# Two gated attention and feed-forward layers on 8 cores: fp8 weights loaded from ScalarE's queue and rounded during the first attention, row rounding in wider operations, expanded keys straight from PSUM

## The edit

- SyncE no longer issues `mask1`, `cst` and `wf8`; ScalarE issues these three before its first computation.
- ScalarE scales all four weight chunks: 0 and 1 between the copies of the queries, 2 and 3 after `probs(2)` and `probs(3)`. VectorE runs binade and rounder of chunk 0 between the first two row maxima and of chunks 1, 2 and 3 in the loop at n = 3, 4, 5. GpSimd adds and subtracts chunk 0 and chunk 1 between the divisions, chunks 2 and 3 after them. Clips of chunks 0 and 1 come right behind the attention, 2 and 3 into gaps of the `y` part. `ws` and its sum no longer share a buffer.
- The rows: `y` is rounded without binade and rounder. `yd` is x minus its mean; ScalarE forms |yd * rs| as `ym`, VectorE `ya`, which is yd * rs / 2^20; then max(ym, floor) - ya and max(ym, floor) - that, so that `yu` is rounded. Only the last step runs in halves. The input scale goes into the variance (`lim`). The clip of `y` moves behind the transposes, where it also copies `yqt` out of PSUM (this was ScalarE's).
- `z`: binade and rounder stay in halves, add, subtract and clip become 512 wide.
- The expanded keys `k1b` come from eight activations on ScalarE out of PSUM, instead of one copy on ScalarE and one 128x1024 product on GpSimd. The 14 warm-up matmuls ahead of the transposes of `y` become 8.

```diff
-            load(mask1[:, :], "mask1")
-            load(cst[:, :], "cst")
-            load(wf8[:, :], "wf8")
...
-            warm(14, O)
+            warm(8, O)
...
-                pe.wait_ge(S["yq"], c // 2 + 1)
+                pe.wait_ge(S["yu"], c // 2 + 1)
                 last = pe.transpose(YQT[c // 2][:, :].bitcast(BF16)[:, c % 2 * P:(c % 2 + 1) * P],
-                                    yq[:, c * P:(c + 1) * P], identb[:, :])
+                                    yu[:, c * P:(c + 1) * P], identb[:, :])
...
+            pe.wait_ge(S["wq8"], NCH)
...
+            act.dma_start(cst[:, :], t["cst"]).then_inc(LD["cst"], 16)
+            act.dma_start(mask1[:, :], t["mask1"]).then_inc(LD["mask1"], 16)
+            act.dma_start(wf8[:, :], t["wf8"]).then_inc(LD["wf8"], 16)
...
-                if h == 0:
-                    weight_scale(0)
+                weight_scale(h)
...
             for n in range(2, BANKS):
                 probs(n)
-            weight_scale(2)
-            weight_scale(3)
+                if n < NCH:
+                    weight_scale(n)
...
-            act.activation(k1[:, :], KV1[:, 0:P], ACT.Copy, scale=float(DH1) ** -0.5).then_inc(S["k1"], 1)
+            for k in range(KV):
+                last = act.activation(k1b[:, k, :], KV1[:, 0:P], ACT.Copy, scale=cst[:, KEYS + k:KEYS + k + 1])
+            last.then_inc(S["k1b"], 1)
...
+            act.wait_ge(S["yd"], 1)
+            act.wait_ge(S["rs"], 2)
+            act.activation(ym[:, :], yd[:, :], ACT.Abs, scale=rs[:, 1:2]).then_inc(S["ym"], 1)
...
             row_max(0)
+            weight_rounder(0)
+            row_max(1)
...
-                if n == 4:
-                    weight_binade(0)
-                if n == 5:
-                    weight_rounder(0)
+                if n < BANKS - 2:
+                    weight_rounder(n - 2)
...
-            for c in range(1, NCH):
-                weight_binade(c)
-            for c in range(1, NCH):
-                weight_rounder(c)
+            for c in range(2):
+                weight_clip(c)
...
-            stats(1, x1[:, :])
...
+            stats(1, x1[:, :], EPS, lim[:, L_IN2:L_IN2 + 1], ALU.add, ALU.mult)
+            dve.tensor_scalar(yd[:, :], x1[:, :], mv[:, 1, 0:1], None, ALU.subtract).then_inc(S["yd"], 1)
+            weight_clip(2)
...
+            dve.tensor_scalar(ya[:, :], yd[:, :], rs[:, 1:2], 1.0 / FP8_SHIFT, ALU.mult, ALU.mult).then_inc(S["ya"], 1)
+            dve.wait_ge(S["ya"], 1)
+            dve.wait_ge(S["ym"], 1)
+            dve.scalar_tensor_tensor(out=yt[:, :], in0=ym[:, :], scalar=FP8_FLOOR, in1=ya[:, :], op0=ALU.max,
+                                     op1=ALU.subtract).then_inc(S["yt"], 1)
+            dve.wait_ge(S["yt"], 1)
             for at in halves:
-                normalise(1, ya[:, at], x1[:, at], rsi[:, 0:1], "ya")
+                dve.scalar_tensor_tensor(out=yu[:, at], in0=ym[:, at], scalar=FP8_FLOOR, in1=yt[:, at], op0=ALU.max,
+                                         op1=ALU.subtract).then_inc(S["yu"], 1)
+            weight_clip(3)
+            for h in range(2):
+                dve.wait_ge(S["yqt_mm"], h + 1)
+                clip(yqt[:, 2 * h:2 * h + 2, :],
+                     YQT[h][:, :].bitcast(BF16)[:, 0:HALF].rearrange("p (c i) -> p c i", c=2)).then_inc(S["yqt"], 1)
...
-            z_binade(0)
-            z_rounder(0)
-            z_binade(1)
-            z_add(0)
-            z_rounder(1)
-            z_subtract(0)
-            z_add(1)
-            z_clip(0)
-            z_subtract(1)
-            z_residual(0)
-            z_clip(1)
-            z_residual(1)
+            dve.wait_ge(S["zm"], 2)
+            dve.tensor_tensor(zt[:, :], za[:, :], zm[:, :], ALU.add).then_inc(S["zt"], 1)
+            dve.wait_ge(S["zt"], 1)
+            dve.tensor_tensor(zu[:, :], zt[:, :], zm[:, :], ALU.subtract).then_inc(S["zu"], 1)
+            dve.wait_ge(S["zu"], 1)
+            clip(zq[:, :], zu[:, :]).then_inc(S["zq"], 1)
...
-            pool.wait_ge(LD["wf8"], 16)
-            pool.wait_ge(S["inv"], 3)
-            pool.tensor_scalar(ws[:, DM:2 * DM], wf8[:, DM:2 * DM], inv[:, 1:2], None, ALU.mult)\
-                .then_inc(S["ws_pool"], 1)
+            weight_add(0)
             for n in range(BANKS - 1):
                 norm(n)
+                if n == 0:
+                    weight_round(0)
+                elif n == 2:
+                    weight_add(1)
+                elif n == 4:
+                    weight_round(1)
             half_norm(BANKS - 1)
-            for c in range(NCH):
-                if c < NCH - 1:
-                    weight_add(c)
+            for c in range(2, NCH):
+                weight_add(c)
                 weight_round(c)
-                if c == 1:
-                    root(1)
...
-            pool.wait_ge(S["k1"], 1)
-            pool.tensor_tensor(k1b[:, :, :], k1[:, :].unsqueeze(1).to_broadcast([P, KV, P]),
-                               cst[:, KEYS:KEYS + KV].unsqueeze(2).to_broadcast([P, KV, P]), ALU.mult)\
-                .then_inc(S["k1b"], 1)
+            root(1)
```

More of the change, by code:

```diff
@@ L48 @@
 EXPONENT = 0x7F80
+FP8_SHIFT = 2.0 ** 20
+FP8_FLOOR = FP8_STEP * FP8_LEAST
 BK, BQ, BV, BO, LNW, HEADS, KEYS, GX, GF, S_IN, S_W, S_OUT, BR = 0, 1, 2, 3, 4, 8, 12, 20, 22, 24, 25, 26, 27
@@ L83, in flamingo_block @@
         F_PROD, F_OUT, F_GOUT, F_GUP = range(4)
+        lim = sb("lim", [P, 2])
+        L_IN, L_IN2 = range(2)
         halfm = sb("halfm", [P, 1]); share = sb("share", [P, P]); spare = sb("spare", [P, 1])
@@ L95, in flamingo_block @@
         prob = sb("prob", [P, P_BUFS, BH, P]); probt = sb("probt", [P, 2, BH * P])
[L97 to L101, removed]
+        y0 = sb("y0", [P, DM]); x1 = sb("x1", [P, DM]); yd = sb("yd", [P, DM]); ya = sb("ya", [P, DM]); ym = sb("ym", [P, DM]); yt = sb("yt", [P, DM])
+        yu = sb("yu", [P, DM], BF16); yqt = sb("yqt", [P, NCH, P], BF16)
+        ws = sb("ws", [P, NCH, DM]); wm = sb("wm", [P, NCH, DM], BF16); wt = sb("wt", [P, NCH, DM])
+        wu = sb("wu", [P, NCH, DM], BF16); wq8 = sb("wq8", [P, NCH, DM], BF16)
+        za = sb("za", [P, DM]); zm = sb("zm", [P, DM], BF16); zt = sb("zt", [P, DM])
+        zu = sb("zu", [P, DM], BF16); zq = sb("zq", [P, DM], BF16)
         x2 = sb("x2", [P, DM])
@@ L105, in flamingo_block @@
         q1 = sb("q1", [P, REP, P])
-        rsb = sb("rsb", [P, P]); k1 = sb("k1", [P, P]); k1b = sb("k1b", [P, KV, P]); v1 = sb("v1", [P, KV, SLOT])
+        rsb = sb("rsb", [P, P]); k1b = sb("k1b", [P, KV, P]); v1 = sb("v1", [P, KV, SLOT])
         o1 = sb("o1", [P, REP, P]); x3 = sb("x3", [P, DM])
@@ L114, in flamingo_block @@
         bn = sb("bn", [P, 4, 6]); mv = sb("mv", [P, 4, 2]); ve = sb("ve", [P, 4]); rs = sb("rs", [P, 4])
-        rsi = sb("rsi", [P, 1])
         SC = [bank("SC%d" % i) for i in range(S_BANKS)]
@@ L133, in flamingo_block @@
                                           "wq1", "wo1", "wlow", "wup")}
-        S = {n: sem(n) for n in """warm_set zeroed q0_zero wq1_mean wmean mud wlow_mean wlow_c rsb_mm rsb mrow bn mv ve rs rsi gain inv fac bqs identb erow
-             xln0 k0_mm q0_mm k0 q0_first q0_second v0_mm v0 kv1_mm k1 v1 k1b ws ws_pool wm_e wm ws_t ws_t_last wu wq8 wq1
+        S = {n: sem(n) for n in """warm_set zeroed q0_zero wq1_mean wmean mud wlow_mean wlow_c rsb_mm rsb mrow bn mv ve rs gain inv fac lim bqs identb erow
+             xln0 k0_mm q0_mm k0 q0_first q0_second v0_mm v0 kv1_mm v1 k1b ws wm_e wm wt wu wq8 wq1
              scores nmax probs probs_half prec prec_half norm norm_half probt_mm probt_mm_half probt pv
-             gelu y_mm y0 x1 ya ye ym yt yu yq yqt_mm yqt z_mm za ze zm zt zu zq x2
+             gelu y_mm y0 x1 yd ya ym yt yu yqt_mm yqt z_mm za ze zm zt zu zq x2
              xht_mm xht q1_mm q1 o1 wo_mm x3 xlt_mm xlt lg_mm low_mm lg nml el rl gup ls ls_mm lst up_mm xo out"""
@@ L360, in _ @@
                     pe.wait_ge(S["yqt"], c // 2 + 1)
-                    pe.wait_ge(S["wq8"], c + 1)
                     last = mm(Z[h][:, 0:HALF], yqt[:, c, :], wq8[:, c, h * HALF:(h + 1) * HALF], start=c == 0,
@@ L449, in weight_scale @@
                     act.wait_ge(S["inv"], 3)
-                c = slice(c * DM, (c + 1) * DM)
-                act.activation(ws[:, c], wf8[:, c], ACT.Copy, scale=inv[:, 1:2]).then_inc(S["ws"], 1)
+                act.activation(ws[:, c, :], wf8[:, c * DM:(c + 1) * DM], ACT.Copy, scale=inv[:, 1:2])\
+                    .then_inc(S["ws"], 1)
+            act.dma_start(cst[:, :], t["cst"]).then_inc(LD["cst"], 16)
+            act.dma_start(mask1[:, :], t["mask1"]).then_inc(LD["mask1"], 16)
+            act.dma_start(wf8[:, :], t["wf8"]).then_inc(LD["wf8"], 16)
             act.wait_ge(LD["cst"], 16)
@@ L528, in _, with stats @@
         def _(dve):
-            def stats(n, src, scale=1.0, eps=EPS):
+            def stats(n, src, first=EPS, second=None, op0=ALU.add, op1=ALU.bypass):
                 dve.bn_stats(bn[:, n, :], src).then_inc(S["bn"], 1)
```

(102 more changed lines are left out.)

## What the kernel has to compute

```python
def quantize_fp8(x, scale):
    return jnp.clip(x / scale, -448.0, 448.0).astype(jnp.float8_e4m3fn)

def _L0_ffn_ref(x, w, input_scale, weight_scale, output_scale):
    a = quantize_fp8(x, input_scale).astype(f32) * input_scale
    b = quantize_fp8(w, weight_scale).astype(f32) * weight_scale
    out = jnp.einsum('bsk,nk->bsn', a, b)
    return quantize_fp8(out, output_scale).astype(f32) * output_scale

x = x + tanh(g_xattn[0]) * L0_xattn(layernorm(x), ctx, mask)   # 4 windows x 8 heads, head size 8
x = x + tanh(g_ffn[0])   * L0_ffn(layernorm(x))                # fp8 in, fp8 weights, fp8 out
x = x + tanh(g_xattn[1]) * L1_xattn(layernorm(x), ctx)         # rmsnorm, 32 heads, 8 key heads, head size 16
x = x + tanh(g_ffn[1])   * L1_ffn(layernorm(x))                # 8 experts of rank 16, softmax router
```

## Where the time went without the edit

| what | value |
|---|---|
| time, median of 3 runs | 85.66 us (85.44 to 85.7) |
| profiled execution, slowest core (core 1), first to last instruction | 82.7 us |
| spans of the 8 cores | 79.9 to 82.7 us |
| mean granted clock, die 0 and die 1 | 0.956 and 0.955 |
| PE busy | 70.0 us, 85% of the span |
| VectorE (DVE) busy | 56.7 us, 68% |
| ScalarE (ACT) busy | 39.6 us, 48% |
| GpSimd (POOL) busy | 32.6 us, 39% |

### Profiler output for the unedited kernel

How to read it: one execution, slowest core, us unless ns; L and a number is a source line. 1 busy time by engine, 2 the same in 40 slices (tenths; PEclk the granted TensorE clock), 3 DMA queues, 4 the chain that set the end, 5 groups by cost and what they waited for, 6 DMA issues and landing times.

```text
span 82.7 us, 1313 instructions; the slowest of 8 cores (79.9 to 82.7 us)
## 1 busy us (share of the span) xinstructions
PE 70.0 (85%) x412; PEld 40.0 (48%) x412; DVE 56.7 (68%) x140; ACT 39.6 (48%) x165; POOL 32.6 (39%) x40
## 2 busy tenths in 40 slices
PE   5999992699999989997007998999999999898950
PEld 2325551255547657432005946867555455436630
DVE  4177790776898899969993698265687769335440
ACT  6000209998678979320003823149798981103200
POOL 6120007563756866899900002005568552002000
PEclk9999999956999999999996599999999999999996
DMA  0789999999100000000000000000000000000003
GB/s 20 143 160 301 309 339 380 358 318 307 64 8 0 4 0 0 0 0 0 0 0 0 8 0 0 0 0 0 0 0 0 0 0 8 0 0 0 0 0 127
DMA packets 2167, 5.90 MB, mean 71 GB/s; under 512 B 369, under 2 KB 881, under 8 KB 1778
## 3 DMA queue, kind: packets, MB, share of 16 engines
q1 hardware_dynamic: 2162, 5.84, 23.0%
HBM read 5.57 MB, written 0.26 MB: 71 GB/s over the span
## 4 chain that ended last, share of the span: by engine, by line
PE 55%; DVE 14%; DMA 12%; POOL 6%; ACT 4%; issue 2%; SPq 2%; DVEq 0%; POOLq 0%
DMA wf<-in_wf 12%; PE PT L221 9%; PE SC L208 9%; PE SC L201 6%; PE B L291 5%; PE O L256 4%; DVE ye L543 4%; DVE ya L538 3%; PE A L275 2%; SPq L154 2%; PE O L183 2%; PE B L275 2%; DVE wm L543 2%; PE PT L369 2%; PE SC L183 2%
## 5 line engine op out<-in xcount | busy, mean ns | idle before, releaser
L435 ACT ACTIVATE prob<-SC,nmax 128x128 f32<-128x128 f32 x64 | 22.5, 372 | 5.7 <-DVE nmax L595 5.7
L840 POOL TENSOR_TENSOR prob<-prob,prec 128x512 f32<-128x512 f32 x14 | 14.6, 1046 | 14.5 <-DVE prec L600 14.5
L595 DVE TENSOR_REDUCE nmax<-SC 128x4 f32<-128x512 f32 x16 | 11.0, 689 | 5.1 <-PE SC L208 3.1
L435 ACT ACTIVATION_READ_ACCUMULATOR prob<-SC,nmax 128x1 f32 x64 | 13.4, 210 | 0.0
L201 PE MATMUL SC<-k,q 128*128 128x512 f32 x16 | 9.4, 682 | 2.2 <-ACT prob L435 2.1
L221 PEld LDWEIGHTS PT<-w,prob 128*128 128x128 f32 x56 | 7.1, 149 | 7.2 <-issue 4.9
L606 DVE COPY probt<-PT 128x512 f32<-128x512 f32 x14 | 9.5, 677 | 1.2 <-PE PT L221 0.9
L835 POOL TENSOR_TENSOR rs<-ve,halfm 128x1 f32<-128x1 f32 x4 | 2.6, 661 | 18.7 <-DVE ve L535 18.7
L221 PE MATMUL PT<-w,prob 128*128 128x128 f32 x56 | 9.4, 295 | 0.2 <-POOL prob L840 0.2
L208 PE MATMUL SC<-k1b,q 128*128 128x512 f32 x16 | 8.3, 612 | 0.0
L183 PE MATMUL SC<-warm_src 128*128 128x512 bf16 x20 | 7.5, 541 | 0.9 <-POOL warm_src L864 0.9
(11 more groups left out here) (161 smaller groups left out, 117.4 us busy)
## 6 DMA issues: line engine op xcount, KB each, us to landing
wf<-in_wf SPq DMA_DIRECT2D x1, 1024.0 KB, 9.5
wq<-in_wq SPq DMA_DIRECT2D x1, 1024.0 KB, 12.5
wo<-in_wo SPq DMA_DIRECT2D x1, 1024.0 KB, 14.8
wkv<-in_wkv SPq DMA_DIRECT2D x1, 512.0 KB, 10.3
wlow<-in_wlow SPq DMA_DIRECT2D x1, 272.0 KB, 14.8
x<-in_x SPq DMA_DIRECT2D x1, 256.0 KB, 3.2
ctxn<-in_ctxn SPq DMA_DIRECT2D x1, 256.0 KB, 5.7
maskb<-in_mask SPq DMA_DIRECT2D x1, 256.0 KB, 9.7
```

The costliest lines, as they stand in the source:

```text
L435: last = act.activation(prob[:, n % P_BUFS, h, :], SC[n % S_BANKS][:, h * P:(h + 1) * P], ACT.Exp, bias=nmax[:, n, h:h + 1], accum_out=psu ...
L595: dve.tensor_reduce(nmax[:, n, :], SC[n % S_BANKS][:, :].rearrange("p (h j) -> p h j", h=BH), AX_X, ALU.max, negate=True).then_inc(S["nmax ...
L840: pool.tensor_tensor(at, at, prec[:, n, :].unsqueeze(2).to_broadcast([P, BH, P]), ALU.mult)\
```

## Expected

Bounds: the fp8 weight load up to 12.5 us, then VectorE's rounding of y beside GpSimd from 36 to 44 us. Gains 0.8 + 4.9 = 5.7 us take 85.7 to 80.0 us, range 78.2 to 82.0.

## Timing with the edit

Run time went down by 4.3%.

The changed kernel takes 82.0 us (81.04 to 83.11, 4 runs) against 85.55 us (84.28 to 85.7, 4 runs) of the kernel before: a ratio of 0.9565, 95% interval 0.9468 to 0.9663. The profiled execution (81.43 us) has a span of 79.6 us on its slowest core, core 4; before it was 82.7 us on core 1.

A forecast was written before the change was run, and what follows sets the result against it.

The forecast's parts named there:

- front: Up to the attention's end: earlier fp8 weight load starts exponentials about 1.8 us earlier, added attention work costs 1.0; net gain 0.8 us.
- middle: VectorE's rounding of y through z: GpSimd's work gone, y's steps run unimpeded, Z's matmuls start sooner; net gain 4.9 us.
- VectorE's shorter queue: Ahead of y: 1.9 us of binades and rounders leave VectorE's queue, but y0's matmuls allow only about 0.2 us gain.
- the mean of wq1: Before y's steps: ScalarE is free only after it, near 36.3 us, so Z's matmuls start near 39.3 instead of 44.3.
- The shorter idle of TensorE: Behind the rounding of y: TensorE waits less, which should spare part of the low clock, gaining 0.4 us.
- the wider z steps: In the z part: wider steps lose the overlap of halves, costing 0.4 us.
- the load: At the start: fp8 weight issued over 1 us earlier by ScalarE, landing near 10 us; scaling and exponentials about 1.8 us earlier.
- the work among the banks: In the attention's eight banks: VectorE and GpSimd take three weight chunks more work; charged 1.0 us.
- The way to the other side: Attention to Z: added work paces all eight banks, late weight chunks hold Z's matmuls; costs 6 us, time 86.2; slower: 0.02.

## Afterwards

### Why the prediction was right in direction and range, and 2 us too low

The measured 82.0 us is the upper edge of the range of 78.2 to 82.0. The direction was understood; that the range held is partly luck, since a front that came out 3.4 us worse than forecast was offset in part by a middle 0.7 us better.

**The main cause.** The change is faster mainly because GpSimd is idle while VectorE rounds y. From the end of y's root to y's first transpose it took 7.70 us before and 2.59 us after, mean of the 8 cores. Three measurements show it. With the old rounding of y put back into the changed kernel the stretch took 3.34 us. With four useless additions given to GpSimd in the changed kernel, right behind y's root, it took 4.40 us, and the kernel took 86.32 us beside 84.89 of the kernel before. With the expanded keys alone moved away from GpSimd in the kernel before, it took 6.00 us. So of the 5.11 us, 4.36 come from unchanged instructions that no longer wait, and 0.75 from the new arithmetic, if the arithmetic is changed last. Its share depends on what GpSimd does: beside GpSimd's weight work, without the product of the keys, the old steps took 6.00 us (the kernel before, keys moved) and the new ones 4.47 us (the changed kernel, weight rounded late again), so there fewer and wider steps are worth 1.53 us. In either order most of the 5.11 us, 3.58 to 4.36, is GpSimd's quiet.

The mechanism is seen in single instructions: the int16 pieces of the binade, two of 128x256, took 3.14 us beside GpSimd's subtractions and product and 0.49 us beside an idle GpSimd. In the kernel before, the subtractions end at 39.52 us and the product at 41.42, and VectorE's next step starts at 41.49:

```profile
37.21 2.31 POOL L862 TENSOR_TENSOR wu<-ws,wm 128x512 bf16<-128x512 f32 x2
...
41.49 0.34 DVE L546 TENSOR_SCALAR ye<-ye 128x256 bf16<-128x256 bf16 x2
```

The Trainium skill, "SBUF — State Buffer", section "Who interferes with whom", says that VectorE and GpSimd share a pair of ports: a VectorE instruction in a two-port mode and a GpSimd instruction shut each other out for the whole instruction, and a VectorE instruction with two inputs in SBUF contends with a GpSimd instruction that reads SBUF. With the useless additions beside them the one-input step of y went from 0.49 to 1.30 us and the two-input step from 0.69 to 1.52 us, which agrees; in which mode a VectorE instruction ran, no trace here shows.

**Middle, forecast 4.9 us.** Right in mechanism and nearly in size. From the end of the attention to the weight's first matmul the kernel went from 14.18 to 8.79 us, 5.39 us less, and from there to x2 another 0.44 us, means of the cores. Of the 0.2 us expected from VectorE's shorter queue ahead of y nothing came: from the attention's end to the start of y's root it took 4.66 us before and 4.72 after. In the prediction ScalarE would be free only after the mean of wq1; so it was: its absolute value began at 38.79 us, behind the copy of the mean, 0.48 us after the root ended at 38.31. The shorter idle of TensorE spared the low clock, as forecast (0.50 before in the first 2.35 us of the z part, 1.00 after), and the wider z steps cost time, as forecast. The timeline has both: the second half of `za` and the last write of x2, first before the change and then after it.

```profile
46.16 0.47 ACT L501 ACTIVATE za<-B,fac 128x256 f32<-128x256 f32 x1 [0.32 <-PE B L362]
...
49.13 0.48 DVE L754 SCALAR_TENSOR_TENSOR x<-zq,fac,x 128x256 f32<-128x256 bf16 x1
```

```profile
42.72 0.47 ACT L504 ACTIVATE za<-B,fac 128x256 f32<-128x256 f32 x1
...
45.69 0.88 DVE L733 SCALAR_TENSOR_TENSOR x<-zq,fac,x 128x256 f32<-128x256 bf16 x2
```

The weight's first matmul began at 44.25 and 41.65 us, so up to the end of `za` it took 2.38 us before and 1.54 after, 0.84 gained where 0.4 was forecast. From there to the end of x2 it took 2.98 and 3.38 us: the 0.4 us that the lost overlap of the halves was priced at.

**Front, forecast a gain of 0.8 us: this step failed.** It was a loss of 2.6 us on the slowest core. It had two terms: the load's, of which nothing came, and the price of the work among the banks, which was too low.

- The load: forecast to land 2.5 us earlier, so that the exponentials start 1.8 us earlier. Issued 1.23 us earlier from its own queue, it took 10.8 instead of 9.5 us on the slowest core and landed at the same moment; in the mean of the cores ScalarE's first scaling started at 11.79 us, before at 11.38. With the loads put back on SyncE it started at 11.34 us, although issued 1.2 us later. The load competes for transfers: with the later loads held back until it had landed, it started at 10.62 us and the kernel took 80.0 us, against 81.11 us with the loads on SyncE, both in one session. The Trainium skill, "DMA: Bandwidth & Descriptors", section "Queues, rings and completion order", says that each transfer engine goes round the queues that have work; the longer transfer (10.8 against 9.5 us, now alone in its queue beside SyncE's) agrees. In the changed kernel the first exponential came 1.01 us later than before (13.38 against 12.37), 0.6 us of it because the scaling of chunk 1 now stands ahead of it: it starts 1.59 us after the first scaling, against 0.98.
- The work among the banks: charged 1.0 us, it cost 3.07 (attention 15.67 to 18.74 us). The reason is, as far as the durations tell, again the wait for GpSimd, which the prediction saw behind the attention and not in it. Chunk 0, rounded before GpSimd had anything to do, took 0.43 and 0.29 us on VectorE. The tile view of the weight's exponents in the changed kernel gives shortest, median and longest duration in ns:

```profile
L546 DVE TENSOR_SCALAR wm<-ws x4: 390/459/902, 13.3 to 24.5; 128x512 int16<-128x512 int16 x4
L549 DVE TENSOR_SCALAR wm<-wm x4: 294/1012/1129, 13.8 to 25.4; 128x512 bf16<-128x512 bf16 x4
```

Three of the four rounders took over a microsecond, beside divisions, additions and subtractions of GpSimd. The timeline shows it for two chunks:

```profile
22.00 1.13 POOL L805 TENSOR_TENSOR prob<-prob,prec 128x512 f32<-128x512 f32 x1
22.26 1.01 DVE L549 TENSOR_SCALAR wm<-wm 128x512 bf16<-128x512 bf16 x1
...
25.04 1.34 POOL L823 TENSOR_TENSOR wu<-wt,wm 128x512 bf16<-128x512 f32 x1
25.40 1.13 DVE L549 TENSOR_SCALAR wm<-wm 128x512 bf16<-128x512 bf16 x1
```

The three chunks in the loop took 4.93 us of VectorE (0.49, 1.01, 0.39, 1.01, 0.90, 1.13); at chunk 0's 0.43 and 0.29 us they would have taken 2.16. VectorE had been busy 13.00 of 16.77 us; it became the pace of the attention, 17.87 of 18.69 us. No run separates the wait from the work itself there: with the weight rounded late, both leave the loop, and the attention gave back 2.77 us.

**What the early rounding is worth.** With the weight rounded late again, and the loads, y, z and keys as changed, the attention was 2.77 us shorter and the stretch behind it 2.70 us longer, an even exchange, and the first exponential came 0.75 us sooner. But TensorE then waits 2.67 instead of 0.91 us before the transposes, the clock falls (0.50 to 0.74 from the weight's first matmul to x2 on the eight cores, against 1.00), and that part takes 5.54 instead of 4.92 us. That kernel took 83.23 us; the changed kernel with only its loads put back on SyncE took 81.11 us in the same session. As far as these runs tell, the early rounding pays through the clock and the slowest core (its span 79.3 us, against 80.5 us in the shortest run with the weight rounded late), not through VectorE's time.

The kernel before with the expanded keys alone moved away from GpSimd says the same. In the mean of the cores the weight's first matmul comes at 42.22 us before, at 40.96 us with the keys alone and at 40.91 us in the changed kernel. Up to that point the other parts of the change together gain nothing: the 3.92 us that they save behind the attention are spent ahead of it and in it (3.87 us). What they add lies behind it, where from the weight's first matmul to x2 the changed kernel takes 4.92 us against 5.22 and its clock stays at 1.00, and in its slowest core (span 79.6 us, against 80.5 us in the shortest run with the keys alone). The means come from one profiled execution of each kernel.

**The sum.** From the slowest core before to the slowest core after: first exponential 0.67 us later, attention 1.92 longer (16.77 to 18.69; that core was already slower than the mean before), behind it 5.19 shorter, Z to x2 0.44 shorter, the rest 0.06: 3.1 us of span. The mean span of the cores fell by 2.0 us (80.96 to 78.94). Forecast were 5.7 us. The middle was sized 0.7 us too small (4.9 against 5.6), the front 3.4 us too favourable (a gain of 0.8 against a loss of 2.6). The way to the other side that the prediction named did come about in part: VectorE paced the attention, at a third to a half of the 6 us given (1.92 to 3.07 us), but no chunk of the weight held up Z's matmuls. (80.0 and 6 us make 86.0, not the 86.2 us named there.)

### What to carry to other kernels

When a VectorE instruction takes several times what the same shape takes elsewhere in the trace, look at what GpSimd does at that moment; both can be moved, and leaving GpSimd idle on the critical stretch may be worth more than a shorter VectorE chain. Work that is moved into a busy loop must be priced at what it takes beside the loop's GpSimd operations, not at what it takes alone. Issuing a load earlier, from a queue of its own, gained nothing while later loads shared the transfers; holding those back did.

### What the runs showed of the hardware that was not expected

- A one-input bf16 step of 128x512 on VectorE (the rounder of a weight chunk) took 0.29 us with GpSimd idle and 1.01 to 1.13 us beside it: 3.5 to 3.9 times as long.
- What GpSimd does beside VectorE decides what fewer and wider steps are worth: the new rounding of y saved 0.75 us with GpSimd idle and 1.53 us beside its weight work.
- With all later loads held back, core 4 moved no bytes from 10.5 to 11.0 us, but the scaling that waits for the load started at 11.19 us. No run here tells what this last part of the wait is.
- With the weight rounded late, a wait of 2.67 us on TensorE ahead of y's transposes was followed by a granted clock of 0.50 to 0.52 (the level of 1.2 GHz) for the 5.7 us from the weight's first matmul to x2, on core 0. On the 32 cores of the four kernels in which this wait was 2.66 to 4.92 us, the mean clock of that stretch was 0.50 to 0.77. In the changed kernel (0.90 to 0.91 us) and with the old rounding of y (1.41 to 1.43 us) it was 1.00 on every core.
